# Convolution taps read from two projection banks, with another order of the calls on every engine

## The diff under test

`raw` is gone. q_s, k_s and v_s grow by three columns and hold the convolution while it is made. Projection j goes to bank j % 2. ScalarE multiplies the bank by tap 0 into the output shifted by three columns and by tap 1 into `tap1`. VectorE adds taps 2 and 3, with the bank as its input, at shifts of one and none. GpSimd sets or copies the three halo columns, and adds `tap1` last. z and the transposed output alternate between banks 0 and 1, with waits to match. The order of the calls changes on all four engines. The 64 steps are written out in both kernels.

```diff
-    raw = sb("raw", [P, NCT, KCONV - 1 + GT])
-    tap1 = sb("tap1", [P, GT])
+    tap1 = sb("tap1", [P, 2, GT])
     th = sb("th", [P, 2, GT])
-    q_s = sb("q_s", [P, 4, GT])
-    k_s = sb("k_s", [P, 4, GT])
-    v_s = sb("v_s", [P, 2, RV, GT])
+    q_s = sb("q_s", [P, 4, GT + KCONV - 1])
+    k_s = sb("k_s", [P, 4, GT + KCONV - 1])
+    v_s = sb("v_s", [P, 2, RV, GT + KCONV - 1])
...
-    def project(pe, hi, lo, cols, it):
+    def project(pe, to, hi, lo, cols, it):
 
         tokens = slice(g_of(it) * GT, (g_of(it) + 1) * GT)
         terms = [(w, x, t) for t in range(HT) for w, x in ((hi, x_hi), (lo, x_hi), (hi, x_lo))]
         for n, (w, x, t) in enumerate(terms):
-            last = pe.matmul(bank[0][:, :], w[:, t, cols], x[:, t, tokens], start=(n == 0), stop=(n == len(terms) - 1))
+            last = pe.matmul(bank[to][:, :], w[:, t, cols], x[:, t, tokens], start=(n == 0), stop=(n == len(terms) - 1))
         return last
 
     def pe_project(pe, it, j):
         if first(it):
             pe.wait_ge(s["wlo_ready"], head(it) * NCT + (j + 1))
 
-        if j == 0:
-            wait(pe, s["raw_ready"], back(it, 1), NCT, NCT)
-            wait(pe, s["z_done"], back(it, 3), RV, RV)
+        if j < 2:
+            wait(pe, s["z_done"], back(it, 3), RV, j + 1)
+            wait(pe, s["conv_step"], back(it, 1), 2 * NCT, 2 * j + 6)
         else:
-            wait(pe, s["raw_ready"], it, NCT, j)
-        project(pe, w_hi, w_lo, slice(j * P, (j + 1) * P), it).then_inc(s["proj_ready"], 1)
+            wait(pe, s["conv_step"], it, 2 * NCT, 2 * j - 2)
+            wait(pe, s["g_ready"], back(it, 3), RV, j - 1)
+        project(pe, j % 2, w_hi, w_lo, slice(j * P, (j + 1) * P), it).then_inc(s["proj_ready"], 1)
 
     def pe_z(pe, it, r, i1):
 
         if first(it):
             pe.wait_ge(s["wzlo_ready"], head(it) * RV + (r + 1))
 
-        if r:
-            wait(pe, s["z_done"], it, RV, r)
-        elif i1:
-            wait(pe, s["raw_ready"], i1, NCT, NCT)
+        if i1:
+            wait(pe, s["conv_step"], i1, 2 * NCT, 2 * r + 6)
         else:
-            wait(pe, s["z_done"], back(it, 1), RV, RV)
-        project(pe, wz_hi, wz_lo, slice(r * P, (r + 1) * P), it).then_inc(s["zp_ready"], 1)
-
-    def act_raw(act, it, j):
+            wait(pe, s["g_ready"], back(it, 1), RV, r + 1)
+        project(pe, r, wz_hi, wz_lo, slice(r * P, (r + 1) * P), it).then_inc(s["zp_ready"], 1)
+
+    def act_taps(act, it, j):
+
+        if j == 0:
+            wait(act, s["qs_ready"], back(it, 4), GC, GC)
+            act.wait_ge(s["convw_ready"], head(it) + 1)
+        elif j == 1:
+            wait(act, s["ks_ready"], back(it, 4), NU, NU)
+        else:
+            wait(act, s["v_ready"], back(it, 2), RV, j - 1)
         wait(act, s["proj_ready"], it, NCT, j + 1)
-        wait(act, s["halo_done"], it, NCT, j + 1)
-        act.activation(raw[:, j, KCONV - 1:], bank[0][:, :], ACT.Copy).then_inc(s["raw_ready"], 1)
+        act.activation(conv_all_out(it, j)[:, KCONV - 1:], bank[j % 2][:, :], ACT.Copy, scale=conv_w[:, j, 0:1])
+        if j < 2:
+            wait(act, s["taps_done"], back(it, 1), NCT, NCT + j - 1)
+        else:
+            wait(act, s["taps_done"], it, NCT, j - 1)
+        act.activation(tap1[:, j % 2, :], bank[j % 2][:, :], ACT.Copy, scale=conv_w[:, j, 1:2]).then_inc(s["scaled_ready"], 1)
 
     def act_ztanh(act, it, r):
         wait(act, s["zp_ready"], it, RV, r + 1)
         wait(act, s["z_done"], it, RV, r)
-        act.activation(zt[:, :], bank[0][:, :], ACT.Tanh, scale=0.5).then_inc(s["zt_ready"], 1)
+        act.activation(zt[:, :], bank[r][:, :], ACT.Tanh, scale=0.5).then_inc(s["zt_ready"], 1)
 
     def dve_z(dve, it, r):
 
         wait(dve, s["zt_ready"], it, RV, r + 1)
         wait(dve, s["g_ready"], back(it, 1), RV, r + 1)
-        dve.scalar_tensor_tensor(out=z_s[:, r, :], in0=zt[:, :], scalar=1.0, in1=bank[0][:, :],
+        dve.scalar_tensor_tensor(out=z_s[:, r, :], in0=zt[:, :], scalar=1.0, in1=bank[r][:, :],
                                  op0=ALU.add, op1=ALU.mult).then_inc(s["z_done"], 1)
 
...
 
-    def pool_halo(pool, it, j):
-
-        wait(pool, s["conv_step"], back(it, 1), 2 * NCT, 2 * j + 2, met=s["conv_loaded"])
-        if first(it):
-            pool.memset(raw[:, j, 0:KCONV - 1], 0.0).then_inc(s["halo_done"], 1)
-        else:
-            pool.tensor_copy(raw[:, j, 0:KCONV - 1], raw[:, j, GT:]).then_inc(s["halo_done"], 1)
-
-    def conv_out(it, j):
+    def conv_all_out(it, j):
         if j < 2:
             return (q_s, k_s)[j][:, ring(it, 4), :]
         return v_s[:, ring(it, 2), j - 2, :]
 
-    def pool_taps(pool, it, j):
-
-        wait(pool, s["raw_ready"], it, NCT, j + 1)
+    def conv_out(it, j):
+        return conv_all_out(it, j)[:, 0:GT]
+
+    def pool_halo(pool, it, j):
 
         if j == 0:
-            wait(pool, s["qs_ready"], back(it, 4), GC, GC)
+            wait(pool, s["qs_ready"], back(it, 4), GC, GC, met=s["conv_loaded"])
         elif j == 1:
             wait(pool, s["ks_ready"], back(it, 4), NU, NU, met=s["conv_loaded"])
         else:
             wait(pool, s["v_ready"], back(it, 2), RV, j - 1, met=s["conv_loaded"])
-        if j == 0:
-            wait_apart(pool, s["convw_ready"], head(it) + 1, s["conv_loaded"])
-        pool.tensor_scalar(conv_out(it, j), raw[:, j, 0:GT], conv_w[:, j, 0:1], 1.0, ALU.mult, ALU.mult)
-        if j:
-            wait(pool, s["taps_done"], it, NCT, j, met=s["conv_loaded"])
+        if first(it):
+            pool.memset(conv_all_out(it, j)[:, 0:KCONV - 1], 0.0).then_inc(s["halo_done"], 1)
         else:
-            wait(pool, s["taps_done"], back(it, 1), NCT, NCT, met=s["conv_loaded"])
-        pool.tensor_scalar(tap1[:, :], raw[:, j, 1:1 + GT], conv_w[:, j, 1:2], 1.0, ALU.mult, ALU.mult).then_inc(s["tap1_done"], 1)
-        wait(pool, s["tap1_done"], it, NCT, j + 1)
-        pool.tensor_tensor(conv_out(it, j), conv_out(it, j), tap1[:, :], ALU.add).then_inc(s["taps_done"], 1)
+            wait(pool, s["taps_done"], back(it, 1), NCT, j + 1, met=s["conv_loaded"])
+            pool.tensor_copy(conv_all_out(it, j)[:, 0:KCONV - 1], conv_all_out(back(it, 1), j)[:, GT:]).then_inc(s["halo_done"], 1)
 
     def dve_conv(dve, it, j, k):
 
+        to = conv_all_out(it, j)[:, KCONV - 1 - k:KCONV - 1 - k + GT]
         if k == 2:
-            wait(dve, s["taps_done"], it, NCT, j + 1)
+            wait(dve, s["scaled_ready"], it, NCT, j + 1)
+            wait(dve, s["halo_done"], it, NCT, j + 1)
         else:
-            wait(dve, s["conv_step"], it, 2 * NCT, 2 * j + k - 2)
-        dve.scalar_tensor_tensor(out=conv_out(it, j), in0=raw[:, j, k:k + GT], scalar=conv_w[:, j, k:k + 1],
-                                 in1=conv_out(it, j), op0=ALU.mult, op1=ALU.add).then_inc(s["conv_step"], 1)
+            wait(dve, s["conv_step"], it, 2 * NCT, 2 * j + 1)
+        dve.scalar_tensor_tensor(out=to, in0=bank[j % 2][:, :], scalar=conv_w[:, j, k:k + 1], in1=to,
+                                 op0=ALU.mult, op1=ALU.add).then_inc(s["conv_step"], 1)
+
+    def pool_add(pool, it, j):
+
+        to = conv_all_out(it, j)[:, 2:2 + GT]
+        wait(pool, s["conv_step"], it, 2 * NCT, 2 * j + 2)
+        pool.tensor_tensor(to, to, tap1[:, j % 2, :], ALU.add).then_inc(s["taps_done"], 1)
 
     def act_tanh(act, it, j):
-        wait(act, s["conv_step"], it, 2 * NCT, 2 * j + 2)
+        wait(act, s["taps_done"], it, NCT, j + 1)
...
+        pool.wait_ge(s["gate2_ready"], head(it) + 1)
...
-    def pe_ot(pe, it, r):
+    def pe_ot(pe, it, r, i1):
         if r == 0:
             wait(pe, s["o_ready"], it, GC, GC)
-            wait(pe, s["g_ready"], back(it, 1), RV, RV)
-        else:
-            wait(pe, s["g_ready"], it, RV, r)
+        if i1:
+            wait(pe, s["conv_step"], i1, 2 * NCT, 2 * r + 2)
+        wait(pe, s["z_done"], it, RV, r + 1)
         for c in range(GC):
-            last = pe.transpose(bank[1][:, c * T:(c + 1) * T], o_s[:, ring(it, 2), r, c, :], ident[:, :])
+            last = pe.transpose(bank[r][:, c * T:(c + 1) * T], o_s[:, ring(it, 2), r, c, :], ident[:, :])
         last.then_inc(s["ot_ready"], 1)
 
     def dve_gate(dve, it, r):
@@ -1036,7 +1043,7 @@
             dve.wait_ge(s["nw_ready"], head(it) + 1)
         wait(dve, s["ot_ready"], it, RV, r + 1)
         wait(dve, s["op_ready"], back(it, 1), HT, HT)
-        dve.scalar_tensor_tensor(out=gated[:, r, :], in0=bank[1][:, :], scalar=nw4[:, r:r + 1], in1=z_s[:, r, :],
+        dve.scalar_tensor_tensor(out=gated[:, r, :], in0=bank[r][:, :], scalar=nw4[:, r:r + 1], in1=z_s[:, r, :],
                                  op0=ALU.mult, op1=ALU.mult).then_inc(s["g_ready"], 1)
...
     def dve_step(dve, i1, i2, i3, i4):
+        if i3:
+            dve_start(dve, i3)
         if i1:
             dve_wsplit(dve, i1, 0)
-        if i3:
-            dve_start(dve, i3)
+            dve_wsplit(dve, i1, 1)
+        if i3:
             dve_resid(dve, i3, 0, 0)
```

(263 more changed lines are left out.)

11 lines of the change are left out of this document (2 added, 9 removed).

## What the kernel has to compute

```python
qkvz = jnp.einsum('bsh,ph->bsp', x, W_qkvz)
...
mixed = jnp.concatenate([q, k, v], axis=-1).transpose(0, 2, 1)
mixed = lax.conv_general_dilated(mixed, conv_w, window_strides=(1,), padding=[(KCONV - 1, 0)], ...
                                 feature_group_count=CONV_DIM)
mixed = jax.nn.silu(mixed).transpose(0, 2, 1)
...
q = _l2norm(q).astype(jnp.float32)
k = _l2norm(k).astype(jnp.float32)
...
def step(state, ts):
    q_t, k_t, v_t, g_t, b_t = ts
    state = state * g_t[..., None, None]
    kv_mem = jnp.einsum('bhk,bhkv->bhv', k_t, state)
    delta = b_t[..., None] * (v_t - kv_mem)
    state = state + jnp.einsum('bhk,bhv->bhkv', k_t, delta)
    o_t = jnp.einsum('bhk,bhkv->bhv', q_t, state)
    return (state, o_t)
...
core = core * lax.rsqrt(jnp.mean(core * core, axis=-1, keepdims=True) + EPS)
core = core * (1.0 + norm_w)
core = core * jax.nn.silu(z)
return jnp.einsum('bsv,hv->bsh', core, W_out)
```

## The kernel as it stood

| | before |
|---|---|
| time, median of 3 runs | 3131.8 us (3127.43 to 3132.26) |
| profiled execution, own time | 3134.93 us |
| profiled execution, span | 3133.2 us |
| TensorE busy | 2781.2 us, 89% |
| VectorE busy | 2387.5 us, 76% |
| ScalarE busy | 1398.5 us, 45% |
| GpSimd busy | 1918.3 us, 61% |
| GpSimd, tap 1 multiplied (L540) | 256 times, 835 ns each |
| GpSimd, taps 0 and 1 added for v (L542) | 128 times, 1451 ns each |
| ScalarE, raw copied from the bank (L490) | 256 times, 596 ns each |

### Profiler output for the unedited kernel

One profiled execution on the slowest core, in us unless ns is written; L12 is line 12 of the kernel. 1 busy time (PEld: TensorE's weight loads), 2 busy tenths in 40 slices (PEclk: granted clock), 3 DMA queues, 4 the chain that ended last, 5 costly groups with the idle time before them and its releaser, 6 DMA issues. The chain is left out here.

```text
span 3133.2 us, 107579 instructions
## 1 busy us (share of the span) xinstructions
PE 2781.2 (89%) x43962; PEld 2255.5 (72%) x43962; DVE 2387.5 (76%) x4885; ACT 1398.5 (45%) x4111; POOL 1918.3 (61%) x2484
## 2 busy tenths in 40 slices
PE   3689999999999999999999999999999999439993
PEld 2577777777777777777777777777777777328872
DVE  3588888998998899898999898888899886411112
ACT  2355555555555555555555555455555554101110
POOL 2667677777777777776777777677777773330003
PEclk9699999999999999999999999999999999569997
DMA  2000000000000000000000000000000000222222
GB/s 104 15 3 6 12 6 12 6 12 6 13 6 13 6 13 6 13 6 13 6 13 6 13 6 13 6 13 6 13 6 13 6 6 3 81 79 88 87 87 89
DMA packets 44107, 70.93 MB, mean 23 GB/s; under 512 B 3952, under 2 KB 32752, under 8 KB 42992
## 3 DMA queue, kind: packets, MB, share of 16 engines
q1 hardware_dynamic: 35312, 50.59, 5.0%
q0 software_dynamic: 3072, 8.39, 0.8%
q10 hardware_dynamic: 5248, 5.24, 0.5%
HBM read 47.44 MB, written 16.78 MB: 20 GB/s over the span
## 5 line engine op out<-in xcount | busy, mean ns | idle before, releaser
L550 DVE SCALAR_TENSOR_TENSOR v_s<-raw,conv_w,v_s 128x512 f32<-128x512 f32 x256 | 318.1, 1262 | 2.4
L490 ACT ACTIVATE raw<-bank 128x512 f32<-128x512 f32 x256 | 152.5, 596 | 371.7 <-PE bank L460 371.7
L950 ACT ACTIVATE u_sb<-bank,k_g 128x128 f32<-128x128 f32 x512 | 167.5, 367 | 279.5 <-PE bank L943 279.1
L587 POOL TENSOR_TENSOR g_m<-upto,g_hl 128x1024 fp32r<-128x1024 f32 x128 | 266.7, 2104 | 2.5 <-POOL g_hl L581 0.4
L664 POOL TENSOR_SCALAR k_d<-k_n,gate 128x128 f32<-128x128 f32 x512 | 263.0, 531 | 0.0
L1053 PE MATMUL bank<-gated,wo_sb 128*128 128x512 f32 x512 | 247.0, 605 | 0.9 <-issue 0.9
L460 PE MATMUL bank<-x_hi,w_hi 128*128 128x512 f32 x512 | 226.4, 442 | 10.7 <-DVE w_lo L440 7.2
L768 DVE TENSOR_TENSOR blk_t<-a_t,m 32x256 f32<-32x256 f32 x256 | 223.5, 873 | 4.7
L985 DVE SCALAR_TENSOR_TENSOR state<-state,gate,bank 128x128 f32<-128x128 f32 x512 | 164.6, 332 | 79.3 <-PE bank L969 79.3
L1808 POOL DMA_INDIRECT y_g<-expert_rows,get_u x32 | 30.3, 947 | 310.1 <-DMA expert_rows<-y_sb 300.6
L935 DVE SCALAR_TENSOR_TENSOR resid<-bank,gate,v_n 128x128 f32<-128x128 f32 x512 | 159.8, 342 | 72.2 <-issue 38.4
(11 more groups left out here) (263 smaller groups left out, 8306.5 us busy)
## 6 DMA issues: line engine op xcount, KB each, us to landing
w_sb<-w SPq DMA_DIRECT2D x16, 1024.0 KB, 9.1
w_sb<-w_heads SPq DMA_DIRECT2D x16, 512.0 KB, 4.2
slot_rows<-oacc SPq DMA_DIRECT2D x5, 1024.0 KB, 8.0
d_sb<-slot_rows SPq DMA_DIRECT2D x8, 640.0 KB, 10.8
expert_rows<-y_sb ACTq DMA_DIRECT2D x8, 640.0 KB, 9.2
w_sb<-w_heads SPq DMA_DIRECT2D x16, 256.0 KB, 3.0
wo_sb<-w_out SPq DMA_DIRECT2D x16, 256.0 KB, 2.6
x_all<-x SPq DMA_DIRECT2D x4, 512.0 KB, 5.2
```

The lines of the kernel that those rows point to most:

```text
L550: dve.scalar_tensor_tensor(out=conv_out(it, j), in0=raw[:, j, k:k + GT], scalar=conv_w[:, j, k:k + 1], in1=conv_out(it, j), op0=ALU.mult, ...
L587: pool.tensor_tensor(g_m[:, n, :, :], upto[:, :].unsqueeze(1).to_broadcast([P, NU, T]), g_hl[:, n, g_of(it) * NU:(g_of(it) + 1) * NU].unsq ...
L950: act.activation(u_sb[:, r, :], scan_cols(r, 1), ACT.Copy, scale=k_g[:, ring(it, 2), c, r:r + 1]).then_inc(s["u_ready"], 1)
```

## A guess before measuring

It took TensorE and VectorE as nearly full, VectorE's pace holding TensorE back. With VectorE relieved, TensorE's idle time and drain would give 2.0 us a step, 128 us in 64 steps: 3004 us, 8 times in 10 between 2885 and 3115.

## Timing with the edit

Run time went down by 0.55%.

The changed kernel takes 3112.36 us (median of 4 runs, 3112.15 to 3118.89) beside 3132.03 us for the kernel before in the same comparison: 19.7 us less, a ratio of 0.9945 with a 95% interval of 0.9928 to 0.9962. Forecast were 3004 us; the gain is 15% of the 128 us that the sum had.

A forecast was written before the change was run, and what follows sets the result against it.

The forecast's parts named there:

- the sum: Whole loop: visible TensorE idle time and drain together give 2.0 us a step, 64x2.0 = 128 us less, so 3004 us.
- VectorE's taps fall from 9.1 to 5.6 us a step, VectorE to some 31 us: VectorE's eight taps a step, read from the bank, not raw: 3.5 us a step less.
- The reason is GpSimd beside it, and blk_t may shrink too: Taps are slow beside GpSimd, which loses about 7 us a step; the four blk_t products beside it may shrink.
- VectorE's pace holds TensorE back: Mid-step, VectorE (35.2 of 39.6 us busy) delays TensorE, which idles 2.0 us a step, about half waiting for blk.
- ScalarE gains four passes and has room: ScalarE takes four more passes a step, about 0.6 us each, and has room for them.
- VectorE leaves the path and TensorE is the sole limit: After the change TensorE alone bounds the step; its idle time and coverable matmul drain together give 2.0 us a step.
- The other side: banks held until VectorE's second tap: Held banks stop projections, transposes and gate: 1 us of new TensorE waiting a step beyond gains, 3195 us; slower 0.17.

## Looking back

### Why the prediction was wrong

The main cause of the measured outcome: the change took the work off VectorE and GpSimd that it was forecast to take, and TensorE's old waits went with it, but TensorE got new waits of almost the same length: one for banks that the taps now hold, and one inside the inverse, where the order changed. In 1900 us of the loop its idle time went from 93.6 to 87.7 us only. With a like relief and nothing else, GpSimd's second pass and addition nearly left out in the old order and with the old banks, the kernel took 3042.6 us, 88 us less than before; the changed kernel took 3112.4 us, 20 us less.

Point by point:

- *VectorE's taps fall from 9.1 to 5.6 us a step, VectorE to some 31 us.* Right, nearly: 4 taps of 0.741 and 4 of 0.75 us are 6.0 us. VectorE is busy 1485.6 of 1900 us, 78% of a step of some 39.3 us, which is 30.7 us.
- *The reason is GpSimd beside it, and blk_t may shrink too.* Right: blk_t's four products fell from 0.878 to 0.416 us each. The Trainium skill (GPSIMD Engine Reference, 1. Specifications) says that GpSimd's interfaces to SBUF are shared with VectorE, with contention for VectorE instructions that have two SBUF inputs. By that rule, the trace agrees: the taps of v fed from raw and blk_t's products, with two such inputs, took 1.28 and 0.88 us beside GpSimd's passes, and 0.84 and 0.53 us with two of GpSimd's three passes nearly left out; a_t, with a bank as an input, took 0.34 us in both kernels. The bank as such isn't the faster source: taps from raw took 0.747 us for k_s once GpSimd was quiet, taps from the bank 0.752 us.
- *VectorE's pace holds TensorE back.* This step was too wide. Half of TensorE's idle time (49.1 of 93.6 us) was a wait for one result, blk, which VectorE makes from the product kk through a_t and blk_t. Nearly leaving out one of VectorE's two taps per projection in the old order, 162 us of its busy time, gave 14.6 us and left that wait at 15.4 us in 15 steps. What counts for it is the length of the stretch between kk and blk, and in it blk_t took 3.56 us beside GpSimd and 1.71 us in the changed kernel, a_t 2.16 us in both.
- *ScalarE gains four passes and has room.* Right as to its busy time, 1542.4 us of 3110.4. But the passes are longer than the copy was, 0.69 and 0.68 us in place of 0.60, and both stand between a projection and VectorE's first tap.
- *VectorE leaves the path and TensorE is the sole limit; its work is only reordered, its idle time gives up to 2.0 us a step and its drain some more; together 2.0.* This is the step that failed. The measured gain is 19.7 / 64 = 0.31 us a step. Of the old idle time, 1.95 us a step (93.6 us in 48 steps), nearly all did go, and in the changed kernel stand 1.8 us: 0.84 us ahead of the transposed outputs (40.2 us in 48 steps), 0.74 us in the inverse (35.7 us, 25.9 of them ahead of its step 7, which now stands right behind step 6), and small ones. Nor is TensorE the sole limit: with one of three products of each projection left out, 2.8 us a step or 180 us by the starts of its matmuls, the changed kernel took 98.5 us less. Of drain (the time in which a matmul ends while nothing follows it) nothing to speak of was won, since TensorE's busy time fell by 5.5 us in all.
- *The other side: banks held until VectorE's second tap.* The mechanism was named, and priced as something that would come beyond all gains or not at all. It came, for 0.84 us a step, inside the gain. It was to be seen in the diff: before, bank 0 was free after one ScalarE copy of 0.60 us, and the transposed output had bank 1 for itself; now a bank is free after two ScalarE and two VectorE passes, 2.9 us, and the outputs need both banks. TensorE had 2.0 us of other work in between.

That these waits cost time, and don't only stand in idle time that some other limit would leave, was shown twice. With ScalarE's second pass nearly left out the changed kernel took 27.9 us less. This also takes 102.3 us of work off ScalarE, but all of TensorE's lost idle time (87.7 to 70.9 us in 1900) was lost ahead of the transposed outputs (40.2 to 22.7). With VectorE's last tap nearly left out it took 34.0 us less, and the same wait fell to 19.9 us. Moving the first transposed output behind 0.9 us of other work gave nothing (3113.3 us), as the second then waited the longer.

Some ends stay open. The waits in the inverse (35.7 us in 48 steps) were not tested by themselves; that they are a price of the new order is argued from the trace. No run has the taps fed from the banks in the old order; the new order with the old taps took 4303.0 us, as VectorE's early taps then waited for GpSimd, and says nothing of the order with the new taps. The division of the 88 us is argued too: 14.6 us for taps that end sooner, by the run with VectorE's last tap nearly left out, and the rest for blk_t.

### What to carry to other kernels

When a busy engine is relieved, ask which wait ends at which instruction, and what stands ahead of that instruction in its queue: the change took 290 us off VectorE and was worth 20 us; taking 162 us off it behind the one stretch that TensorE waited for was worth 15; and 249 us less, that stretch included, with no new wait for a bank, were worth 88.

A change that lets more passes read a PSUM bank makes the bank free later: add up the passes from the writer to the last reader (2.9 us here), and compare with the work that stands between the two uses (2.0 us), before any gain is booked.

The Trainium skill (VectorE: DVE Perf Modes, Rules for kernel authors) gives the choice for work on a matmul's output: take the slower PSUM source, or copy to SBUF first if many operations follow. In these runs the bank was not slower: a tap of k took 0.752 us from it, and 0.747 from the copy while GpSimd was quiet. Each side of the choice had another price in these runs: the copy's taps stood beside GpSimd's passes (1.28 us a tap of v in place of 0.74), and the direct reads held the bank (2.9 us).

### What the runs showed of the hardware

GpSimd ran shorter too, on operations of the same shape, once VectorE's taps read the banks. In the changed kernel its products k_d (128x128) took 378 in place of 532 ns (600 to 2500 us), the additions for v_s 1194 in place of 1451 ns, and the copy of three columns 189 in place of 417 ns. The slowing goes in both directions, as the kernel before with VectorE's last tap nearly left out shows: GpSimd's work was untouched there, and its busy time fell from 1918.3 to 1823.2 us, k_d from 532 to 430 ns and the copy of three columns from 417 to 346 ns. Not every operation got shorter: the additions for v_s took 1582 ns in that run.

A VectorE tap of 8 columns, from raw, took 0.53 and 0.66 us beside GpSimd, not much less than an undisturbed one of 512 columns (0.74 us). This is the kernel before with its last tap nearly left out, VectorE's groups, 600 to 2500 us:

```profile
L551 DVE SCALAR_TENSOR_TENSOR v_s<-raw,conv_w,v_s 128x8 f32<-128x8 f32 x97 | 51.3, 529 | 1.7
...
L551 DVE SCALAR_TENSOR_TENSOR q_s<-raw,conv_w,q_s 128x8 f32<-128x8 f32 x48 | 31.5, 656 | 0.0
L551 DVE SCALAR_TENSOR_TENSOR k_s<-raw,conv_w,k_s 128x8 f32<-128x8 f32 x49 | 11.0, 225 | 0.0
```

The taps of k_s were nearly undisturbed (0.752 us for 512 columns in this run), so 8 columns alone take some 0.225 us. GpSimd then cost the tap of q_s 0.43 us on 8 columns and, at 1.179 us in the same run, 0.43 us on 512; for v_s it was 0.30 and, at 1.129 us, 0.38 us. So what GpSimd costs isn't in proportion to the columns of the VectorE instruction; what exactly it waits for was not tested.

With one product of each projection left out of the kernel before, its mean from 300 to 2600 us was 0.97 of full speed, between the levels of 2.4 and 1.2 GHz, beside 1.00 in the kernel before; TensorE was busy 2073.8 of these 2300 us beside 2184.6. Less work alone doesn't bring the lower clock: with the same product left out of the changed kernel TensorE was busy 2091.2 us of the same stretch, and the clock was 0.99. What made the difference was not tested.
